# Two gated attentions with quantized and routed FFNs: biases as columns spread by products, weighted values by tokens, a softmax from a turned second score product, and the last norm's scale downstream

## The chip, the cores and the metric

The kernel runs on the 8 NeuronCores of one Trainium2 chip. Each core computes 128 of the 1024 tokens (half of one of four sequences) and needs nothing from another core. The metric is the device time in microseconds of the slowest core. Engines are named as in the profile: PE is TensorE (PEld its weight loads), DVE is VectorE, ACT is ScalarE, POOL is GpSimd, SP is the queue of most transfers.

## The reference, cut to what matters

Four residual stages follow each other, each with a layer norm without weights in front and the tanh of a gate behind:

```
x = x + tanh(g_xattn[0]) * L0_xattn(layernorm(x), ctx)      # 16 heads of 16, 256 keys
x = x + tanh(g_ffn[0])   * L0_ffn(layernorm(x))             # ternary weights, int8 activations
x = x + tanh(g_xattn[1]) * L1_xattn(layernorm(x), ctx, mask)
x = x + tanh(g_ffn[1])   * L1_ffn(layernorm(x))             # 16 experts of 176, 6 chosen, one shared
```

Layer 0's attention: q = rms(x Wq + bq) * norm_q, k = rms(ctx Wk + bk) * norm_k (the weights and biases of the image branch), v = ctx Wv + bv; softmax over q k / 4, times v, and an output projection with bias. Layer 1's attention quantizes each token's input and each weight row of q and of the output projection to int8 (largest magnitude by 127), has plain k and v with biases, and adds a mask. The ternary FFN divides each weight matrix by the mean of its magnitudes and rounds to -1, 0, 1. The last stage routes by a sigmoid of the gate logits with a correction bias, in four groups of which two stay, takes six experts, and scales by 2.5; every expert is silu(g) * u times a down matrix.

## The kernel before, in words

It is written engine by engine: each engine has one list of instructions in program order, and semaphores with written-out counts join them. So what stands ahead of an instruction on its engine delays it. Tokens lie on the 128 partitions; the 256 channels are two chunks of 128 where they have to be contracted.

*Opening.* SP's queue carries the context, the key weights, the first two rows of biases and norm weights (each row broadcast over all partitions, L244), the gates and the value weights; ScalarE's queue carries x, the query weights and three further rows. VectorE computes the norm of x, with the square root by POOL (a power, L299). TensorE warms up with 32 products of the identity (keep_warm, L969), turns x, forms the keys in two halves (of_context, L954), the queries (L948) and the values. VectorE adds the key bias (L648), ScalarE squares, POOL takes the roots, VectorE applies root and norm weight (L657), and each of k and q is split in a high and a low part stacked beside each other in blocks of 64 columns (ks, qs), so that one pass of a fast product gives nearly f32 accuracy. TensorE turns those stacks (L990, L960) and ScalarE and VectorE copy them to KS and QS.

*Attention* (`attention`, for both layers). It goes by 8 pairs of heads. Scores of a pair are two products (L1025). In layer 0 VectorE takes the lowest of each row (scores are negated, L714), ScalarE takes exp with it as bias (L510), TensorE turns the four 128x128 blocks (L1035), VectorE or ScalarE copies them to pT (L707, L498), and `weighted` (L1046) multiplies: stationary is a head's 32 columns of values (with ones for the sum), moving are 128 tokens, so that the result has channels on partitions, four heads in four strips of the array. These results are copied (o_t, L734), turned back (L1076) and normalized (L743, L744). The output is turned (L960), copied, projected (L948) and added to x (L775). In layer 1 VectorE adds the mask while it takes the lowest (L721); the rest is the same.

*Beside it.* ScalarE sums the magnitudes of the ternary weights (L455) and later takes their signs (L461) after POOL rounded them (L320); VectorE finds the largest int8 weights of q and o (L764), POOL rounds them (int8_weights, four chunks of three instructions), TensorE turns them (weights_turned) and ScalarE copies them (L552, L554). POOL and ScalarE split the experts' weights in a high and a low part (`split`, L353 and L355, and `split_hi`, L576), VectorE does some of the low parts.

*Norms.* `quantized_norm` takes mean and variance, the largest deviation, waits for POOL's root, and then has three small steps, a scaling and a rounding (xq). TensorE turns xq, ScalarE copies it (turned_int8, L531). The last norm waits for the root before xn (L858).

*Experts.* A pipeline of nine blocks on TensorE: gate_up (L1181), turned_block (L960), down; ScalarE does the silus, VectorE the products with the routing weights.

At the end of layer 1's attention ScalarE's order is:

```
attention(1, lambda p: None)
preload(ACT.Sigmoid)
...
act.wait_ge(sem("ks_ps1"), 4)
split_hi(3)

turned_int8(3, 5)
```

## Time and profile before

| what | us |
|---|---|
| runs shown (three) | 116.0, 116.48, 118.76 |
| median | 116.48 |
| profiled execution | 116.45 |
| its span, core 6 (the slowest) | 114.6 |
| the other cores' spans | 111.4 to 114.5 |
| TensorE, VectorE, ScalarE, POOL busy | 100.3, 78.1, 72.8, 61.9 |

The profiled execution's time is what the metric measures; the span runs from the first to the last instruction of that core in the same execution. TensorE's busy time includes the products that only keep it warm (18.6 us). A busy share over the whole span says little here, as the stages have different limits; the timeline gives the order of the work, and an idle time in brackets names what ended it.

### The profile page before, as it was taken

What the parts mean: (1) busy time and instruction counts of PE and PEld (TensorE: products, weight loads), DVE (VectorE), ACT (ScalarE), POOL (GpSimd) and SP (SyncE); (2) the same over time, 40 slices, a digit from 0 to 9 for tenths busy, and PEclk for the clock granted to TensorE, in tenths of its full rate; (3) what the DMA queues carried; (4) which work ended last, traced back from release to release, by engine and by line L of the source; (5) the groups of instructions that cost most, each with busy time, mean ns of one, the idle gap of its engine ahead of it and who ended that gap; (6) DMA issues with size and microseconds to landing.
All of it is one profiled execution on the core that took longest, in us unless ns stands there. A gap on an engine that the chain in (4) does not pass through costs nothing.

```text
span 114.6 us, 2338 instructions; the slowest of 8 cores (111.4 to 114.6 us)
## 1 busy us (share of the span) xinstructions
PE 100.3 (88%) x842; PEld 85.7 (75%) x843; DVE 78.1 (68%) x216; ACT 72.8 (64%) x143; POOL 61.9 (54%) x69
## 2 busy tenths in 40 slices
PE   2989898889999798867789999688999999999990
PEld 2867697577678666855677768566999999999980
DVE  5312769988985959888589735556898557879231
ACT  2211665999999777893789779888255879321220
POOL 7700710050675796832799970534069999993000
PEclk9999999999999999999999999999988888888888
DMA  2799999999999999999910000000000000000001
GB/s 71 192 155 318 312 305 276 301 353 394 369 298 329 325 292 337 334 307 328 292 76 6 0 3 6 0 0 0 0 0 0 6 0 0 0 0 0 0 9 46
DMA packets 4332, 17.29 MB, mean 151 GB/s; under 512 B 864, under 2 KB 1376, under 8 KB 3040
## 3 DMA queue, kind: packets, MB, share of 16 engines
q1 hardware_dynamic: 3888, 16.35, 46.3%
q10 hardware_dynamic: 432, 0.79, 2.1%
q8 instruction: 7, 0.11, 0.4%
q14 instruction: 5, 0.04, 0.1%
HBM read 17.00 MB, written 0.13 MB: 150 GB/s over the span
## 4 chain that ended last, share of the span: by engine, by line
PE 58%; DVE 18%; ACT 8%; DMA 8%; issue 3%; SPq 1%; POOL 0%; DVEq 0%; ACTq 0%
PE ps L1181 26%; DMA w_all<-in_v_w 8%; PE ps L1046 7%; PE ps L1035 7%; PE ps L960 6%; ACT probs L510 3%; PE ps L1025 2%; PE ps L948 2%; PE ps L954 2%; PE ps L990 2%; DVE pT L804 1%; DVE small L631 1%; DVE small L807 1%; SPq L251 1%; DVE o_tok L744 1%
## 5 line engine op out<-in xcount | busy, mean ns | idle before, releaser
L355 POOL TENSOR_TENSOR moe_lo<-moe,moe_hi 128x704 fp32r<-128x704 f32 (+2 forms) x10 | 17.3, 1752 | 10.5 <-DVE small L926 5.5
L969 PE MATMUL ps<-ident_b 128*128 128x128 bf16 x260 | 18.6, 231 | 2.1 <-POOL ident_b L294 2.1
L969 PEld LDWEIGHTS ps<-ident_b 128*128 128x128 bf16 x260 | 17.0, 105 | 2.9 <-POOL ident_b L294 2.1
L1035 PE MATMUL ps<-ident,probs 128*128 128x128 f32 x64 | 10.4, 285 | 2.0 <-ACT probs L510 1.9
L1035 PEld LDWEIGHTS ps<-ident,probs 128*128 128x128 f32 x64 | 6.8, 142 | 4.9 <-ACT probs L510 2.2
L609 ACT CAST it_hi<-ps 128x384 fp32r<-128x384 f32 (+1 forms) x8 | 3.5, 452 | 10.7 <-PE ps L960 10.7
L1046 PE MATMUL ps<-pT,v_aug 128*32 128x128 f32 x128 | 10.1, 279 | 0.0
L954 PE MATMUL ps<-w_all,ctxT 128*128 128x256 f32 x32 | 9.4, 448 | 0.5 <-DMA w_all<-in_v_w 0.5
L299 POOL TENSOR_TENSOR small<-small,c_half 128x1 f32<-128x1 f32 x7 | 4.0, 579 | 10.3 <-DVE small L651 6.2
L707 DVE COPY pT<-ps 128x512 f32<-128x512 f32 x11 | 7.6, 688 | 2.3 <-PE ps L1035 2.1
L320 POOL TENSOR_SCALAR ffn_raw<-ffn_raw,small 128x2048 f32<-128x2048 f32 x3 | 5.9, 1974 | 5.6 <-DVE small L701 5.6
L954 PEld LDWEIGHTS ps<-w_all,ctxT 128*128 128x128 f32 x32 | 7.0, 225 | 2.2 <-DVE kn L648 0.9
L1181 PE MATMUL ps<-moe_lo,x_hi 128*128 128x352 f32 x32 | 8.4, 348 | 0.0
L907 DVE SCALAR_TENSOR_TENSOR probs<-ps,small,masked_s 128x176 f32<-128x176 f32 x16 | 5.6, 394 | 3.8 <-ACT masked_s L601 2.1
L420 ACT ACT_TABLE_LOAD x5 | 6.4, 1283 | 2.2 <-issue 2.1
L510 ACT ACTIVATE probs<-ps,nmin 128x256 f32<-128x256 f32 x16 | 6.7, 494 | 1.5 <-DVE nmin L714 1.4
L1046 PEld LDWEIGHTS ps<-pT,v_aug 128*32 128x32 f32 x128 | 5.8, 109 | 2.4 <-issue 1.2
L510 ACT ACTIVATE probs<-masked_s,nmin 128x256 f32<-128x256 f32 x16 | 6.9, 502 | 0.4 <-DVE nmin L721 0.4
L1181 PE MATMUL ps<-moe_hi,x_hi 128*128 128x352 f32 x24 | 7.0, 379 | 0.0
L1025 PE MATMUL ps<-KS,QS 128*128 128x256 f32 x32 | 6.8, 313 | 0.1
L917 DVE TENSOR_TENSOR it_lo<-ps,it_hi 128x384 fp32r<-128x384 f32 (+1 forms) x8 | 4.1, 523 | 3.7 <-ACT it_hi L609 3.7
L721 DVE CUSTOM_DVE_ANT_0 masked_s<-ps,neg_mask 128x256 f32<-128x256 f32 x16 | 6.0, 420 | 1.0 <-PE ps L1025 0.6
(220 smaller groups left out, 265.1 us busy)
## 6 DMA issues: line engine op xcount, KB each, us to landing
moe<-in_moe SPq DMA_DIRECT2D x4, 1088.0 KB, 18.8
ffn_raw<-in_moe SPq DMA_DIRECT2D x2, 1088.0 KB, 9.9
moe<-in_moe SPq DMA_DIRECT2D x2, 960.0 KB, 20.1
w_all<-in_moe SPq DMA_DIRECT2D x1, 1088.0 KB, 13.9
ffn_raw<-in_ffn_g SPq DMA_DIRECT2D x1, 1024.0 KB, 11.7
ffn_raw<-in_ffn_u SPq DMA_DIRECT2D x1, 1024.0 KB, 13.2
ffn_raw<-in_ffn_d SPq DMA_DIRECT2D x1, 1024.0 KB, 17.4
wide<-in_wide SPq DMA_DIRECT2D x1, 640.0 KB, 16.6
```

The lines of the kernel that those rows point to most:

```text
L355: ins = g.tensor_tensor(moe_lo[j][n], moe_raw[j][n], moe_hi[j][n], ALU.subtract)
L420: a.activation(dummy[:, 1:2], dummy[:, 0:1], func)
L510: ins = a.activation(probs[:, (p % 3) * 512 + h * S:(p % 3) * 512 + (h + 1) * S], src, ACT.Exp, scale=-1.0, bias=nmin[:, head:head + 1])
L707: v.tensor_copy(pT[:, (p % 2) * 512:(p % 2 + 1) * 512], bank(PT_BANK + p % 2)).then_inc(sem(f"pT_dve{layer}"), 1)
L721: ins = v.tensor_tensor_reduce(out=masked_s[:, (p % 2) * 512 + h * S:(p % 2) * 512 + (h + 1) * S], in0=ps[:, S_BANK + p % 3, h * S:(h + 1) ...
L954: ins = m.matmul(acc, ctxT[:, k * S + j * P:k * S + (j + 1) * P], w[name][:, k * D:(k + 1) * D], start=k == 0, stop=k == KC - 1)
L960: ins = m.transpose(dst[:, k * P:(k + 1) * P], src[:, k * P:(k + 1) * P], identity[:, :])
L969: m.matmul(bank(b, P), ident_b[:, :], ident_b[:, :], start=True, stop=True)
L1025: ins = m.matmul(ps[:, S_BANK + p % 3, h * S:(h + 1) * S], QS_h[:, p, h], KS[layer][:, p * S:(p + 1) * S], start=True, stop=True)
L1035: ins = m.transpose(ps[:, PT_BANK + p % 2, n * P:(n + 1) * P], probs[:, (p % 3) * 512 + n * P:(p % 3) * 512 + (n + 1) * P], ident[:, :])
L1046: ins = m.matmul(ps[at:at + VP, PV_BANK[quad], col:col + P], v_aug[layer][:, (j * NH + head) * VP:(j * NH + head + 1) * VP], pT[:, (p % 2) ...
L1181: ins = m.matmul(acc, lhs, rhs, start=first and i == 0, stop=last and i == len(terms) - 1)
```

## The change

- **Biases and norm weights of layer 0 as columns.** The five vectors come as a tensor of 10 columns (cols0, on ScalarE's queue between x and the query weights), no longer as broadcast rows. ScalarE scales the identity by the key bias's column; a product of ones with that diagonal (`spread`) puts the bias in all rows of the accumulator, and the key products add to it. POOL does the same for the query bias and for the product of both norm weights, which is now applied to q alone; these two rows are copied from PSUM (rows0). The value bias is added to the turned output (turned_outputs).
- **Opening.** TensorE's warming products read a tile that VectorE sets first, and there are 40. Keys are squared and split directly from PSUM; the norm's scale of x goes in with the query bias. All four groups of key stacks are turned before the queries.
- **Layer 0's softmax.** After the scores, the lowest of a row is written in a spare column of qs; TensorE turns that pair again (max_rows), a strip with the lowest values is copied into QS (highest, by ScalarE for one head and VectorE for the other), against a column of -1 in ks. A second score product with KS stationary gives scores with keys on partitions, already shifted (shifted_scores), and ScalarE's exp writes pT itself. The four turnings of probabilities and their copies go.
- **Weighted values by tokens**, in both layers: pT is stationary, 17 columns of values and ones are moving; the result has tokens on partitions. The copies o_t and their turnings go. In layer 0 the output is turned, biased and projected in two halves.
- **Sums and scales.** The sums of the first two ternary matrices are divided between ScalarE and VectorE, inside layer 0's attention. The largest int8 weights are found in two parts, the second behind norm 2; POOL's int8 chunks 2 and 3, TensorE's and ScalarE's weights_turned(1) move behind (or to the end of) layer 1's attention. The index table of the routing is summed behind layer 1's xq, and ScalarE makes two small tables of it.
- **Norms.** POOL gives eps times the square root, so that a quantized norm has one small step fewer before xq; the scale itself follows behind. The last norm only subtracts the mean; its scale goes into the sigmoid, the silus, the shared expert and the routing weights.

```diff
-WIDE = ["k0_b", "k0_norm", "q0_b", "q0_norm", "v0_b", "k1_b", "v1_b", "o0_b", "q1_b", "o1_b"]
-WARM_UP = 32
+COLS0 = ["k0_b", "q0_b", "k0_norm", "q0_norm", "v0_b"]
+WIDE = ["q0_b", "qk0_norm", "k1_b", "v1_b", "o0_b", "q1_b", "o1_b"]
+WARM_UP = 40
...
-            load_rows(sp, 0, 2, "rows_k0")
+            load(w["v0"], t["v0_w"], "v0")
             load(gates[:, :], t["gates"].partition_broadcast(P), "gates")
...
+            def root_scaled(n, eps):
+                root(es_x[n - 1], ve[n], "ln_var", "ln_root", nth=n + 1, power=1)
+                link(g.tensor_scalar(ve[n], ve[n], 1.0 / (eps * eps), 0.0, ALU.mult, ALU.add))
+                g.tensor_tensor(r127[n], ve[n], c_half[:, 0:1], ALU.pow).then_inc(sem("ln_rstd"), 1)
...
+            pool.wait_ge(sem("ld_cols0"), 16)
+            link(g.tensor_scalar(col0["q0_norm"], col0["q0_norm"], -HD ** -0.5, 0.0, ALU.mult, ALU.add))
+            link(g.tensor_tensor(col0["k0_norm"], col0["k0_norm"], col0["q0_norm"], ALU.mult))
+            for i, n in enumerate(("q0_b", "k0_norm")):
+                for k in range(KC):
+                    at = (KC * (i + 1) + k) * P
+                    ins = g.tensor_scalar(diag0[:, at:at + P], ident[:, :], col0[n][:, k:k + 1], 0.0, ALU.mult, ALU.add)
+            ins.then_inc(sem("diag0_q"), 1)
...
-            int8_weights((2,))
             pool.wait_ge(sem("f_hq1"), 1)
-            int8_weights((3,))
             pool.wait_ge(sem("ld_moe1"), 16)
             pool.wait_ge(sem("pv"), PAIRS)
             split(1, HI, (0, 1))
-            root(r127[2], ve[2], "q1_var", "q1_rstd")
+            root_scaled(2, Q8_EPS)
...
+            pool.wait_ge(sem("w8_scale"), 2)
+            int8_weights((2, 3))
...
-            root(r127[3], ve[3], "m_var", "m_rstd")
+            root(r127[3], ve[3], "ln_var", "ln_rstd", nth=4)
+            pool.wait_ge(sem("ln_rstd"), 4)
+            g.tensor_scalar(rstd25, r127[3], ROUTE_SCALE, 0.0, ALU.mult, ALU.add).then_inc(sem("rstd25"), 1)
...
+            act.wait_ge(sem("const"), 1)
+            act.wait_ge(sem("ld_cols0"), 16)
+            for k in range(KC):
+                ins = a.mul(diag0[:, k * P:(k + 1) * P], ident[:, :], col0["k0_b"][:, k:k + 1])
+            ins.then_inc(sem("diag0_k"), 1)
...
+            def highest(p):
+                act.wait_ge(sem("qm_ps"), p + 1)
+                a.copy(QS_h[96:P, p, 1], ps[96:P, MAX_BANK[p], 0:P]).then_inc(sem("qm_act"), 1)
+            def shifted_exp(p):
+                act.wait_ge(sem("pT_ps"), p + 1)
                 if p >= 2:
-                    act.wait_ge(sem("pv"), layer * PAIRS + p - 1)
-                a.copy(pT[:, (p % 2) * 512:(p % 2 + 1) * 512], bank(PT_BANK + p % 2)).then_inc(sem(f"pT_act{layer}"), 1)
-            def attention(layer, beside):
+                    act.wait_ge(sem("pv"), p - 1)
+                a.activation(pT[:, (p % 2) * 512:(p % 2 + 1) * 512], bank(SHIFTED_BANK[p % 2]), ACT.Exp, scale=-1.0).then_inc(sem("exp"), 1)
...
+                        evacuate(p - 1)
+                evacuate(PAIRS - 1)
+                weights_turned(1)
+            attention_0()
+            ternary_sign(0)
             weight_sum(2, "ffn_d")
             preload(ACT.Silu)
-            ternary_sign(0)
+            ternary_sign(1)
...
-            weights_turned(1)
-            query_hi(1)
+            act.wait_ge(sem("q_tok"), 1)
+            a.copy(qs_h[:, :, HD:2 * HD].bitcast(F32R), heads(q_tok)).then_inc(sem("q_stack1"), 1)
             query_stacks(1)
-            attention(1, lambda p: None)
+            attention_1()
...
+            act.wait_ge(sem("index"), 1)
+            a.activation(behind_e, index, ACT.Copy, bias=0.5 - TOP_K)
+            a.activation(behind_g, index[:, 0:NG], ACT.Copy, bias=0.5 - TOP_GROUPS).then_inc(sem("behind"), 1)
             act.wait_ge(sem("ks_ps1"), 4)
             split_hi(3)
...
+            a.activation(scores, bank(0, NE), ACT.Sigmoid, scale=r127[3]).then_inc(sem("scores"), 1)
...
+                lowest(0)
+                lowest(1)
+                highest(0)
+                turned_query_stacks(0, (1,))
                 for p in range(PAIRS):
...
+                    if p + 1 < PAIRS:
+                        highest(p + 1)
+                    if p + 2 < PAIRS:
+                        lowest(p + 2)
+                    if p in (1, 2, 4, 5):
+                        i = (1, 2, 4, 5).index(p)
+                        dve.wait_ge(sem("ld_ffn_g" if i < 2 else "ld_ffn_u"), 16)
+                        v.tensor_reduce(wsum[:, 2 * i:2 * i + 1], ffn_raw[:, 2 * i * PIECE:(2 * i + 1) * PIECE], AX.X, ALU.add,
+                                        apply_absolute_value=True).then_inc(sem("wsum_dve"), 1)
+                    if p == 6:
+                        weight_scales(0)
+                weight_scales(1)
+                weights_range(0)
+                normalize(0, 0, QUADS - 1)
+                turned_outputs(0)
+                normalize(0, QUADS - 1, QUADS)
...
+            def weights_range(x):
+                part = slice(2 * x, 2 * x + 2)
                 dve.wait_ge(sem("ld_l1"), 16)
...
+                link(v.tensor_reduce(wam[:, part], raw_l1[:, 2 * x * D:2 * (x + 1) * D].rearrange("p (c n) -> p c n", c=2),
+                                     AX.X, ALU.max, apply_absolute_value=True))
+                link(v.tensor_scalar(w8s[:, part], wam[:, part], 1.0 / 127.0, Q8_EPS, ALU.mult, ALU.max))
+                v.reciprocal(w8r[:, part], w8s[:, part]).then_inc(sem("w8_scale"), 1)
...
-                dve.wait_ge(sem(f"{stage}_rstd"), 1)
-                link(v.tensor_scalar(s_x[n - 1], dm[n - 1], r127[n], eps, ALU.mult, eps_op))
-                link(v.reciprocal(rs_x[n - 1], s_x[n - 1]))
-                link(v.tensor_scalar(rr_x[n - 1], rs_x[n - 1], r127[n], 127.0, ALU.mult, ALU.mult))
+                dve.wait_ge(sem("ln_root"), n)
+                link(v.tensor_scalar(rs_x[n - 1], dm[n - 1], 1.0 / 127.0, es_x[n - 1], ALU.mult, eps_op))
+                link(v.reciprocal(rr_x[n - 1], rs_x[n - 1]))
                 link(v.tensor_scalar(rounded[:, 0:D], xd[:, :], rr_x[n - 1], ROUND, ALU.mult, ALU.add))
                 v.tensor_scalar(xq[:, :], rounded[:, 0:D], ROUND, None, ALU.subtract).then_inc(sem("xq"), 1)
-            quantized_norm(1, "f", FFN_EPS, ALU.add)
+                dve.wait_ge(sem("ln_rstd"), n + 1)
+                link(v.tensor_scalar(s_x[n - 1], rs_x[n - 1], r127[n], None, ALU.mult))
...
...
+            quantized_norm(2, Q8_EPS, ALU.max)
+            weights_range(1)
+            dve.wait_ge(sem("q_ps"), 2)
...
             v.tensor_scalar(xq[:, :], rounded[:, 0:D], ROUND, None, ALU.subtract).then_inc(sem("xq"), 1)
+            v.tensor_reduce(index, tri_raw.rearrange("p (e f) -> p f e", e=NE), AX.X, ALU.add).then_inc(sem("index"), 1)
             dve.wait_ge(sem("o1_ps"), 1)
...
-            variance(3, "m_var", 1.0)
-            dve.wait_ge(sem("m_rstd"), 1)
-            v.tensor_scalar(xn[:, :], X[:, :], mv[3][:, 0:1], r127[3], ALU.subtract, ALU.mult).then_inc(sem("xn_m"), 1)
+            link(v.bn_stats(st[3], X[:, :]))
+            link(v.bn_aggr(mv[3], st[3]))
+            v.tensor_scalar(xn[:, :], X[:, :], mv[3][:, 0:1], None, ALU.subtract).then_inc(sem("xn_m"), 1)
+            v.tensor_scalar(ve[3], mv[3][:, 1:2], LN_EPS, 1.0, ALU.add, ALU.mult).then_inc(sem("ln_var"), 1)
...
+            def spread(acc, first, count):
+                return m.matmul(acc, ones[:, :], diag0[:, first * D:(first + count) * D], start=True, stop=count > 1)
...
+            pe.wait_ge(sem("warm"), 1)
+            for _ in range(WARM_UP):
+                m.matmul(bank(4, P), hq[:, 0:P], hq[:, 0:P], start=True, stop=True)
+            pe.wait_ge(sem("diag0_k"), 1)
+            for j in range(HALVES):
+                spread(bank(K0_BANK[j], D), 0, 1)
...
+            def weighted(layer, p):
+                for h in range(2):
+                    for j in range(HALVES):
+                        head = 2 * p + h
+                        block = h * HALVES + j if layer else j * 2 + h
+                        ins = m.matmul(ps[:, PV_BANK[head // 4], head * VP:head * VP + HD + 1],
+                                       pT[:, (p % 2) * 512 + block * P:(p % 2) * 512 + (block + 1) * P],
+                                       v_aug[layer][:, (j * NH + head) * VP:(j * NH + head) * VP + HD + 1],
+                                       start=j == 0, stop=j == HALVES - 1)
+                ins.then_inc(sem("pv"), 1)
...
+                def shifted_scores(p):
+                    pe.wait_ge(sem("qm_act"), p + 1)
+                    pe.wait_ge(sem("qm_dve"), p + 1)
+                    if p == 1:
+                        pe.wait_ge(sem("KS0_act"), 4)
+                    if p >= 2:
+                        pe.wait_ge(sem("exp"), p - 1)
+                    for j in range(HALVES):
+                        ins = m.matmul(ps[:, SHIFTED_BANK[p % 2], j * 2 * P:(j + 1) * 2 * P], KS[0][:, p * S + j * P:p * S + (j + 1) * P],
+                                       QS[:, p * 2 * P:(p + 1) * 2 * P], start=True, stop=True)
+                    ins.then_inc(sem("pT_ps"), 1)
...
+                scores(0, 0)
+                scores(0, 1)
+                query_stacks(0, 1)
+                max_rows(0)
+                of_context("v0", ps[:, KV_BANK, D:2 * D], 1).then_inc(sem("v0_ps"), 1)
+                shifted_scores(0)
+                scores(0, 2)
+                for p in range(PAIRS - 1):
+                    max_rows(p + 1)
+                    if p + 3 < PAIRS:
+                        scores(0, p + 3)
+                    if p >= 1:
+                        weighted_0(p - 1)
+                    shifted_scores(p + 1)
+                    if p == 5:
+                        weight_sum(0)
+                    if p == 6:
+                        weight_sum(1)
+                weighted_0(PAIRS - 2)
+                turned_output(0)
+                weighted_0(PAIRS - 1)
+                projected_output(0)
+                keep_warm(4, 3)
+                turned_output(1)
+                keep_warm(4, 3)
+                projected_output(1).then_inc(sem("o0_ps"), 1)
...
+                wait_evac(pe, PAIRS - 1)
+                weighted(1, PAIRS - 1)
+                weights_turned(1)
```

## Rows read from the trace of the kernel before

**Rows 1.** The page, part 4: shares of the span in the chain, by line.

```profile
PE ps L1181 26%; DMA w_all<-in_v_w 8%; PE ps L1046 7%; PE ps L1035 7%; PE ps L960 6%; ACT probs L510 3%; PE ps L1025 2%; PE ps L948 2%; PE ps L954 2%; PE ps L990 2%; DVE pT L804 1%; DVE small L631 1%; DVE small L807 1%; SPq L251 1%; DVE o_tok L744 1%
```

**Rows 2.** Timeline, opening: start us, us, engine, line, operation, count, idle before and releaser.

```profile
2.09 3.59 PE L969 MATMUL ps<-ident_b 128*128 128x128 bf16 x32 [2.09 <-POOL ident_b L294]
...
6.70 3.70 PE L954 MATMUL ps<-w_all,ctxT 128*128 128x256 f32 x8
...
10.56 0.76 DVE L648 TENSOR_TENSOR kn<-ps,wide 128x256 f32<-128x256 f32 x2 [4.39 <-DMA wide<-in_wide]
...
17.72 0.96 PE L1025 MATMUL ps<-KS,QS 128*128 128x256 f32 x6
```

**Rows 3.** Timeline of TensorE, layer 0, one pair step and the next.

```profile
26.05 0.65 PE L1035 MATMUL ps<-ident,probs 128*128 128x128 f32 x4
26.46 0.48 PE L1025 MATMUL ps<-KS,QS 128*128 128x256 f32 x2
26.88 0.63 PE L1046 MATMUL ps<-pT,v_aug 128*32 128x128 f32 x8
27.44 0.39 PE L1002 MATMUL ps<-small,ones 128*128 128x4 f32 x2
27.68 0.63 PE L1035 MATMUL ps<-ident,probs 128*128 128x128 f32 x4
```

**Rows 4.** Timeline of TensorE, the gate product and what follows it.

```profile
77.66 0.62 PE L948 MATMUL ps<-gate_w,turned 128*128 128x16 f32 x4 [0.46 <-ACT turned L591]
78.12 1.73 PE L1181 MATMUL ps<-moe,turned 128*128 128x352 f32 x5
```

**Rows 5.** Timeline, the end of layer 0's attention.

```profile
30.30 1.27 DVE L764 TENSOR_REDUCE small<-raw_l 128x2 f32<-128x512 f32 x2
...
32.25 0.29 DVE L734 COPY o_t<-ps 128x128 f32<-128x128 f32 x1
...
34.53 1.10 PE L948 MATMUL ps<-w_all,turned 128*128 128x256 f32 x4 [0.16 <-DVE turned L771]
...
35.67 0.48 DVE L775 SCALAR_TENSOR_TENSOR X<-ps,gates,Xb 128x256 f32<-128x256 f32 x1 [1.29 <-PE ps L948]
```

**Rows 6.** Timeline of ScalarE ahead of the first quantized product.

```profile
35.51 1.28 ACT L420 ACT_TABLE_LOAD   x1
...
36.92 1.99 ACT L461 ACTIVATE ffn_w<-ffn_raw,small 128x2048 bf16<-128x2048 f32 x1
...
39.60 0.37 ACT L531 COPY xqT<-ps 128x256 bf16<-128x256 bf16 x1 [0.70 <-PE ps L960]
```

**Rows 7.** Timeline, from layer 1's last weighted values to the experts' input.

```profile
69.16 0.63 PE L1046 MATMUL ps<-pT,v_aug 128*32 128x128 f32 x8
...
70.24 2.18 ACT L576 CAST moe_hi<-moe 128x704 fp32r<-128x704 f32 x3
...
70.35 1.73 PE L969 MATMUL ps<-ident_b 128*128 128x128 bf16 x28
...
72.28 0.29 DVE L849 TENSOR_SCALAR xq<-masked_s 128x256 bf16<-128x256 f32 x1
...
72.95 0.37 ACT L531 COPY xqT<-ps 128x256 bf16<-128x256 bf16 x1 [0.54 <-PE ps L960]
...
75.31 1.46 ACT L576 CAST moe_hi_gu<-moe 128x704 fp32r<-128x704 f32 x2
...
76.29 0.41 DVE L858 TENSOR_SCALAR xn<-X,small 128x256 f32<-128x256 f32 x1 [0.67 <-POOL small L299]
...
77.23 0.37 ACT L591 COPY turned<-ps 128x256 f32<-128x256 f32 x1 [0.46 <-PE ps L960]
```

**Rows 8.** Timeline, around layer 1's query.

```profile
51.78 0.58 DVE L831 TENSOR_REDUCE small<-tri_raw 128x16 f32<-128x256 f32 x1
...
51.92 0.29 PE L960 MATMUL ps<-ident_b,xq 128*128 128x128 bf16 x2 [1.37 <-DVE xq L787]
...
53.81 0.58 ACT L552 COPY l1w<-ps 128x512 bf16<-128x512 bf16 x1 [1.20 <-PE ps L1135]
```

499 lines of the change are left out of this document (236 added, 263 removed).

## Prediction, made before the change was run

> **What bounds the kernel now.** I read the page first. Core 6, the slowest, spans 114.6 us and the profiled execution took 116.45, so 1.85 lie around the span; the median of the runs shown is 116.48, so the sum below, made against 116.45, stands for the median too. The chain of waits by line [rows 1] shall be read as: a quarter is the experts' products (L1181), which the change does not shorten; the rest is a thread through the two attentions and the small steps between them. Then I read the timeline along that thread.
>
> In the opening TensorE has its key products early, but VectorE adds the key bias only at 10.56, with 4.39 us idle before it that end with the transfer of the bias rows; the first score products of layer 0 start at 17.72 [rows 2]. In each attention TensorE is the bound. One pair step [rows 3] goes: four transposes from 26.05, two score products from 26.46, the weighted values from 26.88 to 27.44; 1.39 us. At the end of layer 1 the thread is VectorE to L849 (72.28), TensorE, then ScalarE's copy at 72.95; ScalarE had just finished the three casts L576 that began at 70.24, so the casts were free [rows 7].
>
> **The opening.** The bias rows no longer come by a broadcast transfer; the key bias becomes a diagonal, spread by full products. The start of the thread becomes the key weights' landing (the products began at 6.70) and TensorE's speed. The 32 warming matmuls took 3.59 us and the eight key instructions 3.70 [rows 2], that is 0.46 each; of the same eight, the later, fast ones take about half: four of 256 columns end 1.10 after their start in layer 0's projection [rows 5]. The granted clock is written as full there, but the durations are those of 1.2 GHz. The change warms from about 1.0 instead of 2.09, and for longer, so I expect the faster level before the key products are through. Four spreading instructions for the keys (1.0 to 1.8) lie before the landing. End of key products: about 9.2 (8.6 to 11). From there to the first scores: square 0.5, mean 0.2, root 0.6, row copy 0.6, q product and its sum 1.0 and 0.5, two more VectorE passes, the square root again, two stack passes, four transposes and their copies: together 6.5, where before 10.56 to 17.72 took 7.16; two groups of key transposes (eight instructions at 0.10) no longer stand between. First scores at 15.7 to 15.8: a gain of 1.9 (0.5 to 2.7). The four POOL diagonals and ScalarE's two are covered by the wait for the key weights; if cols0 landed late they would cost what it is late.
>
> **Layer 0's attention.** Softmax no longer needs transposed probabilities: removed are 4 transposes (0.41) and a copy per pair. Added: one transpose (0.10), two more score products, and the weighted values change sides: 8 instructions, each loading 128x128 of f32 weights for 17 columns. Rows before have no such product in this loop; the nearest are the gate product, whose four instructions start at 77.66 and give way at 78.12 [rows 4], 0.115 each, and the sum with four columns, 27.44 to 27.68, 0.12 each [rows 3]; from below the f32 transposes, 0.10 each. I take 0.112, so 0.9 per pair (0.82 to 0.96) in place of 0.56. Two scores cost 0.27 where nothing follows with another shape: six took 0.96 with the drain of the last [rows 2]. Step: 0.10+0.27+0.27+0.90 = 1.55 against 1.39. ScalarE has a small copy (0.3, by L734's 0.29 [rows 5]) and an exp over 512 columns (0.66, by L552's 0.58 [rows 8] for a copy), VectorE a small copy and a reduction of such a tile (0.64, half of L764 [rows 5]); in four steps each also sums a piece of 512 columns, 0.7 to 0.9. Both are about covered by 1.55. The start costs about 1.4 beside the work (lowest, transpose, copies, exp in a row), with half of the value product (four instructions, 0.98) moved in. From first scores to the end of pair 6's shifted scores: 13.5.
>
> Then the tail. On VectorE, weight_scales(1) (0.5) and weights_range(0), a reduction of 0.64 (half of the 1.27 of L764) with two small ones (0.18 each, more for the first), now stand before normalize (0.6) [rows 5]: o_tok comes about 2.5 after the sum's product, TensorE has only 0.9 of pair 6 to do and waits 1.6 to 1.75 before it may do pair 7. Queued behind that wait are turned_output(0), pair 7 and all the rest of TensorE. End of pair 7: 17.15 after the first scores, against 14.4 before (17.72 to about 32.13, just ahead of L734): +2.75. After it the copy of o_t with its transpose (0.75), half of the projection (0.5) and half of the turned copy go: X began 3.5 after, and will 2.05 after [rows 5]: -1.45. The first quantized norm loses one scalar step on VectorE: -0.25. The copy xqT, at 39.60, moves by -1.9+2.75-1.45-0.25 = -0.85. ScalarE comes close behind: from the rounded gate weights (POOL 2.0 after pair 6's scales), two signs and a sum of 2.0 each and the table load of 1.28 [rows 6], it is free about 38.4, and xqT is wanted at 38.7. So if TensorE's wait of 1.7 went away, only 0.3 of it would be won.
>
> **Between the layers.** Norm 2 loses the same 0.25, but weights_range(1) (1.2) takes the place of the index work in front of q (0.58 [rows 8] and two small ones, 1.1), and ScalarE's two copies for the output weights (0.58 [rows 8] and a little less) leave the query path: in all -0.25. POOL's int8 work on chunks 2 and 3 (2.7) goes behind the first splits: POOL ends its splits near 71, wanted at 72.66 or later, cost 0. The second root on POOL and the f_scale behind it lie under the transposes and products of the FFN; uncovered, 0.9.
>
> **Layer 1's attention.** Only the weighted values change: a step is 0.41+0.27+0.90 = 1.58 for 1.39 [rows 3]; seven steps of +0.17 to +0.19, the last pair +0.2: +1.4 (0.8 to 2.0).
>
> **Layer 1's end.** Here is the largest term. The weighted values end at W, 69.8 before (69.16 plus 0.63), and xqT started at W+3.15 [rows 7]. VectorE gets shorter: xq at about W+1.9 instead of W+2.8. But look at ScalarE's order: after pair 7's evacuation it must wait for TensorE's turned output weights (W+0.9), copy twice (to W+1.75), load the sigmoid table (to W+3.2; before, this lay under pair 7), wait for index, which VectorE issues behind xq and which takes 0.58 [rows 8], write behind_e and behind_g (0.35), and cast three pieces for split_hi(3), 2.18. All of that is queued ahead of xqT: W+5.65. That is +2.5, where the casts had been free. Even without the tables the row order gives xq+0.6+0.35+2.2, W+5.05.
>
> The last norm's scale is taken out of the way of xn (0.82: POOL's root and hand-overs [rows 7]). ScalarE however still has split_hi(4) and two pieces of split_hi(5) after xqT, to 75.31+1.46 = 76.77, and only then takes the copy that stood at 77.23. So 0.45 of the 0.82 is won. The scale as an operand in the silu, the products and comb costs nothing that I can see: same instructions. Experts: unchanged.
>
> **The sum:** -0.85-0.25+1.4+2.5-0.45 = +2.35, so 116.45+2.35 = **118.8**.
>
> **Rivals.** (A) *TensorE's clock falls in the new wait.* After 28 warming matmuls TensorE would idle about 3.5 us for xqT; so far its idle of 1.37 ahead of L960 at 51.92 [rows 8] is the longest that I found after the opening, and the 28 warming matmuls at 70.35 [rows 7] still go at the fast level. In the opening the slow level outlasted the first 32. The 46 warming matmuls behind the output product would then take 0.11 instead of 0.06 each at least for a part: 5.0 for 2.7, of which about 0.9 is covered; +1.5, so 120.3. The Trainium skill, TensorE: Matmul & The Clock Gate, section "HAM oscillation", says that long idle gaps bring the half clock back; by that rule this case would happen on some cores. Chance 0.2.
>
> (B) *The 17-column products are cheap* (the other side). If weight loading hid, eight would take what warming matmuls take, 28 in 1.73 [rows 7], 0.06 each: 0.5 per pair, both layers' steps fall to about 1.17, near ScalarE's 1.15. That is 0.4 in about 14 steps, -5.7: 113.1. It decides below some 0.08 each. The same TensorE page, section "Back-to-back issue gap", puts 1 to 64 columns at about 60 cycles, 25 ns, which would give this case or more. The gate product speaks against: same shape, same types, 0.115. Chance 0.07.
>
> (C) *The opening gives all it can and attention 0 hides its waits:* keys done at 8.6, scores 0.7 earlier, 0.10 per weighted instruction (-0.1 a step, 15 steps, of which ScalarE's order behind layer 0 lets 1.2 through). Then 118.8-0.7-1.2 = 116.9. Chance 0.25.
>
> (D) The forecast itself: 0.48.
>
> A measurement of this kernel can tell about 2%, 2.3 us, from no change, so 118.8 sits right on that bound: half of (D) falls within 2%. Slower: 0.24+0.2, about 0.45; same: 0.24+0.25, 0.48; faster 0.07. Range: from (C) at 116.9, a little lower for the opening's own bound, to (A) with 0.12 per weighted instruction, 120.3+0.5: 116.7 to 120.9.
>
> **What would show it.** First scores near 15.8; the weighted instructions in steps of about 0.11; TensorE idle for 1.7 ahead of turned_output(0); in layer 1 the step 1.58; and above all ScalarE's xqT starting some 5.6 after the last weighted product with casts directly before it, VectorE and TensorE idle. I am wrong if that copy comes before the casts end, or if the two attentions are no longer than before.

## The result, and the profile after

The changed kernel takes **128.45 us** (median of four runs, 127.55 to 135.43) where the kernel before, on the same chip, takes 116.67. The ratio is 1.088, with a 95% interval of 1.067 to 1.108: slower. The prediction was 118.8 in a range of 116.7 to 120.9, so it is wrong by 9.65 us, and the truth lies outside the range. In some executions the chip is in a slower state; they are left out of every ratio here, the times are medians of all executions, and where no ratio is given too few were left for one.

The profiled execution took 127.55 us. Its page (core 5) begins so; the row PEclk is the granted clock of TensorE in 40 equal slices:

```profile
span 125.8 us, 2269 instructions; the slowest of 8 cores (122.2 to 125.8 us)
...
PE   6579988999998998978478999948899999996991
PEld 6557776999998785868367999838779999995980
...
PEclk9977999955555589999999999686799999999999
...
POOL moe_lo L373 14%; PE ps L1088 13%; PE ps L1018 6%; PE ps L1000 5%; PE ps L1280 5%; DMA cols<-in_cols 4%; PE ps L1164 3%; PE ps L1079 3%; PE ps L1117 3%; PE ps L994 3%; PE ps L1011 3%; PE ps L1006 2%; PE ps L1194 2%; PE ps L1044 2%; PE ps L1107 1%
```

The last line is the chain of waits by line. The weighted values (L1088) now hold 13% of it, and DMA cols<-in_cols stands in it with 4%. GpSimd's 14% at L373 lie in the experts, from 97 us on, whose length hardly changed (last line of the table below). The row PEclk says more: six slices of about 3.1 us stand at 5, in and just behind the attention of layer 0, where TensorE (row PE) is busy nine tenths and more in all slices but one. That is the level of 1.2 GHz, not 2.4, in one of the busiest parts of the kernel.

**Where the time went.** I cut each core's profile at the same instructions, and take the median over the eight cores (us):

| stretch | before | changed | core 5 of the changed | forecast of the difference |
|---|---|---|---|---|
| start to first scores of layer 0 | 17.43 | 17.85 | 17.94 | -1.9 |
| to X after layer 0 | 17.95 | 21.64 | 26.16 | +1.3 |
| X to the first xqT | 3.94 | 4.61 | 4.35 | -0.25 |
| to the first scores of layer 1 | 16.77 | 16.68 | 16.22 | -0.25 |
| to the third xqT | 16.58 | 22.21 | 20.27 | +3.9 |
| to the copy of the turned xn | 4.28 | 5.27 | 5.26 | -0.45 |
| to the last accumulated output | 32.59 | 32.94 | 32.92 | 0 |

The attention of layer 0 lost 3.7 on the median core and 8.2 on the slowest; layer 1 and its end 5.6 and 3.7; the opening gave nothing. One thing makes the rows add up to more than the times do: in the profiled execution of the kernel before, cores 6 and 7 took some 2.2 us longer than the others for the last stretch, at a granted clock of 0.81, and core 6 was the slowest. So 10.9 us lie between the two profiled executions, where the rows of core 5 differ from the medians before by 13.6.

**Layer 0's clock.** Two stretches of the changed kernel by windows (columns: length; busy time and instructions of PE, PEld, DVE, ACT, POOL; granted clock; DMA share; GB/s), on core 5:

```profile
24.00:30.00 6.00, 6.00 (x34) 6.00 (x32) 3.79 (x9) 3.47 (x9) 0.00 (x0) 0.55 0.93 231
30.00:36.00 6.00, 6.00 (x30) 6.00 (x30) 2.75 (x8) 2.63 (x8) 0.78 (x1) 0.50 1.00 345
```

The kernel before, core 5, as busy and at full clock:

```profile
24.00:30.00 6.00, 6.00 (x64) 4.30 (x58) 5.42 (x13) 6.00 (x15) 0.91 (x2) 1.00 0.88 204
```

The timeline of TensorE in the changed kernel, core 5 (start, length, idle time before in brackets):

```profile
22.14 0.33 PE L1107 MATMUL ps<-ident,qs 128*128 128x128 f32 x1 [0.20 <-DVE qs L733]
22.24 0.47 PE L1079 MATMUL ps<-KS,QS 128*128 128x256 f32 x2
22.55 0.96 PE L1088 MATMUL ps<-v_aug,pT 128*128 128x17 f32 x8
23.36 0.48 PE L1117 MATMUL ps<-QS,KS 128*128 128x256 f32 x2
23.68 0.27 PE L1107 MATMUL ps<-ident,qs 128*128 128x128 f32 x1
...
24.03 1.16 PE L1088 MATMUL ps<-v_aug,pT 128*128 128x17 f32 x8
25.02 0.77 PE L1117 MATMUL ps<-QS,KS 128*128 128x256 f32 x2
...
28.37 0.41 PE L1107 MATMUL ps<-ident,qs 128*128 128x128 f32 x1
28.44 0.78 PE L1079 MATMUL ps<-KS,QS 128*128 128x256 f32 x2
29.01 1.72 PE L1088 MATMUL ps<-v_aug,pT 128*128 128x17 f32 x8
30.57 0.78 PE L1117 MATMUL ps<-QS,KS 128*128 128x256 f32 x2
31.14 0.41 PE L1107 MATMUL ps<-ident,qs 128*128 128x128 f32 x1
```

A pair step goes from one L1107 to the next: 22.14 to 23.68 is 1.54, the 1.55 of the forecast. From 28.37 to 31.14 it is 2.77. Between lie no idle times: the level fell at 24.6, inside the group that starts at 24.03. On the seven other cores it fell later, at 29.5 to 32.5, on each of them still ahead of TensorE's wait for the first turned output, and with no idle time over 0.21 since the first scores. Between 30 and 36 us all eight cores show 0.50 to 0.71. Before, the stretch as busy has PEld busy 4.30 of 6.00 us instead of 6.00.

**The opening**, ScalarE and then TensorE of core 5:

```profile
6.43 0.69 ACT L449 ACTIVATE diag<-ident,cols 128x128 f32<-128x128 f32 x2 [2.79 <-DMA cols<-in_cols]
9.36 0.37 ACT L453 COPY turned<-ps 128x256 f32<-128x256 f32 x1 [2.23 <-PE ps L1011]
11.06 0.39 ACT L456 ACTIVATE masked_s<-ps 128x256 f32<-128x256 f32 x1 [1.33 <-PE ps L1000]
```

```profile
9.12 2.82 PE L1000 MATMUL ps<-w_all,ctxT 128*128 128x256 f32 x8
```

The diagonals could not be made before 6.43, TensorE spreads them from 7.17, turns xn, and starts the eight key products at 9.12 (6.70 before, [rows 2]), in 2.82 us at a partly low clock. First squares at 11.06, where the end of the key products was expected at 9.2 (8.6 to 11).

**Layer 1's end**, ScalarE of core 5:

```profile
80.27 0.59 ACT L585 COPY l1w<-ps 128x512 bf16<-128x512 bf16 x1 [2.30 <-PE ps L1233]
80.75 0.48 ACT L587 ACTIVATE sw_row<-ps,gates 128x256 f32<-128x256 f32 x1
81.25 1.28 ACT L441 ACT_TABLE_LOAD   x1
...
82.65 0.20 ACT L614 ACTIVATE small<-small 128x16 f32<-128x16 f32 x1
82.76 0.19 ACT L615 ACTIVATE small<-small 128x4 f32<-128x4 f32 x1
82.85 2.17 ACT L609 CAST moe_hi<-moe 128x704 fp32r<-128x704 f32 x3
84.94 0.36 ACT L564 COPY xqT<-ps 128x256 bf16<-128x256 bf16 x1
85.20 2.19 ACT L609 CAST moe_hi<-moe 128x704 fp32r<-128x704 f32 x3
```

and TensorE:

```profile
77.78 1.31 PE L1088 MATMUL ps<-v_aug,pT 128*128 128x17 f32 x10
...
80.02 2.99 PE L1018 MATMUL ps<-ident_b 128*128 128x128 bf16 x28
...
85.35 0.39 PE L994 MATMUL ps<-l1w,xqT 128*128 128x256 bf16 x2 [2.22 <-ACT xqT L564]
85.58 4.36 PE L1018 MATMUL ps<-ident_b 128*128 128x128 bf16 x46
89.77 0.39 PE L1011 MATMUL ps<-ident,xn 128*128 128x128 f32 x2
```

The weighted values end at W = 79.09 and xqT starts at W+5.85 (W+5.73 to W+6.09 on the eight cores), with the queue that was foretold ahead of it. The 46 warming products take 4.36, 0.095 each where 28 took 1.73 before [rows 7], and the turning of xn waits for their end, though xn was written from 87.86.

### The profile page after: what moved, and what is told of

Its sections match the earlier page's. It is cut to its first block, busy times and chain, and to the rows that moved or that the text cites. A ratio compares the mean times of both kernels' runs of the same rounds, so it can differ in the third digit from the quotient of the medians.

```text
span 125.8 us, 2269 instructions; the slowest of 8 cores (122.2 to 125.8 us)
## 1 busy us (share of the span) xinstructions
PE 109.4 (87%) x797; PEld 99.2 (79%) x797; DVE 76.5 (61%) x214; ACT 73.9 (59%) x144; POOL 65.8 (52%) x83
## 4 chain that ended last, share of the span: by engine, by line
PE 51%; DVE 16%; POOL 14%; ACT 7%; DMA 4%; issue 4%; POOLq 1%; ACTq 0%; DVEq 0%
POOL moe_lo L373 14%; PE ps L1088 13%; PE ps L1018 6%; PE ps L1000 5%; PE ps L1280 5%; DMA cols<-in_cols 4%; PE ps L1164 3%; PE ps L1079 3%; PE ps L1117 3%; PE ps L994 3%; PE ps L1011 3%; PE ps L1006 2%; PE ps L1194 2%; PE ps L1044 2%; PE ps L1107 1%
## 5 line engine op out<-in xcount | busy, mean ns | idle before, releaser
L373 POOL TENSOR_TENSOR moe_lo<-moe,moe_hi 128x704 fp32r<-128x704 f32 (+2 forms) x10 | 17.3, 1752 | 13.0 <-DVE small L972 6.5
L1088 PEld LDWEIGHTS ps<-v_aug,pT 128*128 128x128 f32 x128 | 20.9, 247 | 0.1
L1088 PE MATMUL ps<-v_aug,pT 128*128 128x17 f32 x128 | 20.4, 296 | 0.0
L1018 PE MATMUL ps<-ident_b 128*128 128x128 bf16 x184 | 15.5, 252 | 0.0
L1018 PEld LDWEIGHTS ps<-ident_b 128*128 128x128 bf16 x184 | 14.4, 117 | 1.1 <-issue 0.6
L1280 PE MATMUL ps<-moe_lo,x_hi 128*128 128x352 f32 x32 | 7.7, 322 | 0.0
L638 ACT ACTIVATE masked_s<-ps,small 128x352 f32<-128x352 f32 x9 | 5.0, 554 | 4.3 <-PE ps L1280 4.3
L371 POOL TENSOR_SCALAR moe_hi<-moe 128x704 fp32r<-128x704 f32 (+2 forms) x6 | 4.5, 761 | 4.0 <-DVE qs L879 2.2
L485 ACT ACTIVATE ffn_w<-ffn_raw,small 128x2048 bf16<-128x2048 f32 x3 | 6.0, 1996 | 0.2 <-POOL ffn_raw L337 0.2
L1079 PEld LDWEIGHTS ps<-KS,QS 128*128 128x128 f32 x32 | 5.1, 207 | 1.1 <-DVE QS L715 1.1
L1280 PE MATMUL ps<-moe_hi,x_lo 128*128 128x352 f32 x24 | 5.8, 323 | 0.0
```

The source lines that it names most:

```text
L373: ins = g.tensor_tensor(moe_lo[j][n], moe_raw[j][n], moe_hi[j][n], ALU.subtract)
L485: a.activation(ffn_w[:, i * KC * F:(i + 1) * KC * F], ffn_raw[:, i * KC * F:(i + 1) * KC * F], ACT.Sign, bias=minus_round).then_inc(sem(f" ...
L1018: m.matmul(bank(b, P), ident_b[:, :], ident_b[:, :], start=True, stop=True)
L1079: ins = m.matmul(ps[:, S_BANK + p % (3 if layer else 2), h * S:(h + 1) * S], QS_h[:, p, h], KS[layer][:, p * S:(p + 1) * S], start=True, s ...
L1088: ins = m.matmul(ps[:, PV_BANK[head // 4], head * VP:head * VP + HD + 1], pT[:, (p % 2) * 512 + block * P:(p % 2) * 512 + (block + 1) * P] ...
L1280: ins = m.matmul(acc, lhs, rhs, start=first and i == 0, stop=last and i == len(terms) - 1)
```

## The experiments

All but e4 are edits of the changed kernel. The edits are shown shortened: a line in words stands for the code that does it. Two theories ran through them: **T1**, the weighted products by tokens (a new 128x128 weight load for 17 columns) bring the low clock; **T2**, TensorE's new waits bring it.

**e1_cols32**: the moving matrix is 32 columns wide; 15 of them are not used.

```
-  ps[:, bank, head*VP : head*VP+HD+1]     v_aug[..., : +HD+1]
+  ps[:, bank, head*VP : (head+1)*VP]      v_aug[..., : +VP]
```

> The changed kernel, but the weighted values move all 32 columns that a head has in v_aug instead of 17, in both layers; the weight loads, their number and every wait stay. Theory 1 (the clock falls because these products move few columns while the next weights load): the same step, but more columns moved in it, so the granted clock in the loop of layer 0 stays high on more cores; the slowest core's x behind layer 0 comes at 38 or earlier instead of 44.1, the time falls from 127.6 to 121-124. Theory 2 (the clock falls because TensorE waits, at the start of the loop and ahead of the first turned output): no wait is changed, so the same low stretches and 126-129. If the products themselves cost by their columns, a step of 8 goes from 0.90 to over 1.0.

125.33 us, ratio 1.075 (1.060 to 1.089), between the two forecasts. On each core the clock falls somewhere from 29.3 to 35.1 us. In this one profile no core lost it as early as core 5 of the changed kernel (24.6), but nearly twice the columns alone do not hold it.

**e2_warm6**: in layer 0, `keep_warm(6, 2)` ahead of each pair's weighted products.

> The changed kernel with six warming products of 128 columns (0.056 each at the fast level) ahead of each pair's weighted values in layer 0 only. Theory 1: the loop keeps the fast clock on all cores, a step goes from 1.55 to about 1.9 instead of 2.77 at the slow level, and x behind layer 0 comes at about 40 on every core, none at 44; time 123-126. Theory 2: the warming products fill no wait of the tail, the clock falls as before and the loop only becomes longer: 129-131. In either theory the low stretch at the end of layer 1's attention stays.

126.82 us (126.64 to 127.25), slower than the 123 to 126 of theory 1. Through the loop of the pairs the clock is 1.00 on all eight cores. It falls behind it, during TensorE's wait of 0.94 for the first turned output on three cores (at 32.6 to 33.4) and at the end of the layer on the others (37.5 to 38.8); in 58:64, on most cores, and at the end of layer 1 it is low as in the changed kernel. So the warming products hold the clock in the loop, but a step costs 1.88 with them: from first scores to X it takes 21.39 (median) for 21.64, and 23.05 instead of 26.16 on the slowest core.

**e3_w8_early**: the int8 work on layer 1's output weights at its old places on all four engines (ScalarE's copies ahead of layer 1's attention, the group thresholds behind xqT).

```
   (ScalarE)
-  weights_turned(1)          # last in layer 1's attention, ahead of the third xqT
...
+  weights_turned(1)          # behind turned_int8(2, 6), ahead of that attention
```

> The changed kernel with the output's int8 weights back where they were before the change (POOL's chunks 2 and 3, the turned weights on TensorE, ScalarE's two copies ahead of layer 1's query), and with ScalarE's two routing tables behind the copy xqT of layer 1's output instead of ahead of the casts L609. My prediction's largest term says that ScalarE's order delays that copy: it then starts about 2.7 to 3 after the last weighted product instead of 5.8, and the experts' input comes about 2.5 to 3 earlier; time 127.6 - 2.8 = 124.8. Rival: TensorE's low clock there (46 warming products in 4.4) sets the time, so most of the 3 us is not won: 126.5 or more.

125.81 us (123.06 to 126.45), where 124.8 was expected. The third xqT comes 17.43 after the first scores of layer 1 (median), 16.80 on the best core, against 22.21. Part of that is the clock, which was low at 58:64 in the changed kernel and is at 1.00 on all cores here; the part of the order is read behind W. On core 3, at full clock there, the weighted values end at 73.42:

```profile
73.73 2.17 ACT L610 CAST moe_hi<-moe 128x704 fp32r<-128x704 f32 x3
75.81 0.36 ACT L564 COPY xqT<-ps 128x256 bf16<-128x256 bf16 x1
```

That is W+2.38 (2.38 to 3.24 on the eight cores), against W+5.73 or more: the largest term of the forecast is confirmed by its removal. So the order costs some 3.4, more than the 2.7 seen against the kernel before (W+3.15), because the way behind W became 0.8 shorter by the same change (no copy and turning of o_t). The low clock in layer 0 stays, and the time from X to xqT too.

**e4_tokens_alone**: the kernel before, with nothing but the weighted values by tokens, in both layers.

```
-  matmul(ps[at:at+VP, ...], v_aug[...], pT[...])          # 128 columns
+  matmul(ps[:, ...], pT[...], v_aug[..., :HD+1])          # 17 columns, no o_t, no turning back
```

> The kernel before with one part of the change alone: weighted values by tokens in both layers (8 instructions of 17 columns for a pair, o_t and its turnings gone). Everything else is as before. Theory 1: the clock falls in a part of one or both attentions; each pair step is 1.58 for 1.39 at the fast clock and about 2.8 at the slow one; +1.4 per layer minus 0.75 each for the gone copies, plus 2 to 6 for the clock: 119-124. Theory 2 (waits, which come with other parts): clock stays, 117.5-118.5.

126.49 us: five executions of 126.32 to 126.93 and one of 121.27. Even that one is 4.2 above the slowest of seven executions of the kernel before in the same session (117.11). In the profiled one, of 126.6, the cores differ so much that they are compared one by one. First core 3, then core 5, in the same two windows:

```profile
24.00:30.00 6.00, 6.00 (x58) 6.00 (x58) 4.87 (x11) 5.63 (x14) 0.54 (x1) 1.00 0.97 231
30.00:36.00 6.00, 5.84 (x56) 5.50 (x56) 3.92 (x14) 5.62 (x7) 4.99 (x6) 1.00 0.99 332
```

```profile
24.00:30.00 6.00, 6.00 (x34) 6.00 (x33) 3.50 (x6) 3.96 (x12) 0.00 (x0) 0.55 1.04 331
30.00:36.00 6.00, 6.00 (x31) 6.00 (x32) 2.01 (x7) 2.49 (x4) 2.35 (x2) 0.50 1.01 328
```

One program, one execution: core 3 needs 18.25 from the first scores to X, nearly as the old form (17.95), core 5 needs 27.42. From 24 to 30 both are busy without a break, and on core 5 the last idle time ahead of the fall (24.6) was 0.20, at 22.7. Three of the eight cores lost the clock in layer 0 (from 24.6, 32.6 and 34.3), five did not. Which core is the slow one changes from execution to execution, but in five of six there is one of 124.5 or more, at a mean granted clock of 0.89. The metric is the slowest core, so the kernel pays for it. No other part of the change is needed for this.

**e5_channels**: the changed kernel with the weighted values by channels again, with e3's edit and e6's order.

The copies o_t and their turnings come back with it; five warming products stand at the end of layer 1's attention, and of layer 0's tail four have another place.

> The changed kernel with the values weighted by channels again (the matrix of the moving operand 128 columns wide, four heads' outputs stacked, then turned with a copy and a transpose, as in the kernel before), the output weights' int8 work at its old places as in e3_w8_early, and the three ready quads of layer 0 normalized ahead of weight_scales(1). Theory 1, the 17-column products are what lowers TensorE's clock in the attention of layer 0: the granted clock stays at 1.00 from 24 to 40 us on every core, X after layer 0 is written at 36.5 to 38.0 on all cores (37.2 to 42.3 with tokens in e3_w8_early), and the kernel takes 118 to 121 us (e3_w8_early: 125.8). Theory 2, the waits of TensorE at the end of layer 0 and the second score product's steps lower it, whatever the shape of the weighted products: the clock still falls on several cores between 30 and 42 us and the time stays at 124 to 127.

117.87 us, ratio 1.018 (1.006 to 1.031). All eight cores stand at 1.00 from 18 to 42 us and from first scores to X they need 19.22 to 19.25, a spread of 0.03 where the changed kernel has 4.5. Core 3, the slowest:

```profile
24.00:30.00 6.00, 5.81 (x51) 3.90 (x52) 5.36 (x12) 5.05 (x15) 0.00 (x0) 1.00 1.04 350
30.00:36.00 6.00, 4.97 (x44) 3.15 (x43) 4.58 (x18) 4.45 (x9) 2.36 (x3) 1.00 1.01 334
```

TensorE is idle more than in the changed kernel, and keeps its clock. e3 and e6 show that the two other edits don't do this alone. T1 stands in this form, that the products by tokens bring the fall; T2 falls for the loop of layer 0.

The 19.24 has a second lesson: at full clock and with the old products, layer 0 still needs 1.3 more than before (17.95). A step takes 1.43, or 1.63 where VectorE sums a piece, though TensorE has only 1.20 to do by the forecast's own terms. VectorE of core 3 in one such step:

```profile
24.77 0.28 DVE L746 CAST QS<-ps 32x128 fp32r<-32x128 f32 x1
25.09 0.69 DVE L741 TENSOR_REDUCE qs<-ps 128x2 fp32r<-128x512 f32 x1
25.69 0.68 DVE L760 TENSOR_REDUCE small<-ffn_raw 128x1 f32<-128x512 f32 x1
26.40 0.28 DVE L746 CAST QS<-ps 32x128 fp32r<-32x128 f32 x1
```

It is busy throughout, so it sets these steps. With the weighted values by tokens at full clock (core 0 of the changed kernel) the steps with scores take 1.53 to 1.63: in this loop most of what the new products cost on TensorE lay under VectorE's work.

**e6_tail**: VectorE normalizes the three ready quads ahead of `weight_scales(1)`; `weights_range(0)` goes behind the turned outputs.

> The changed kernel with VectorE normalizing the three ready quads of layer 0 ahead of weight_scales(1), and weights_range(0) behind the turned outputs; all else as changed. Theory 1 (the products' shape): the wait of TensorE before the first turned output falls from about 1.7 us to under 0.5, X after layer 0 comes 1 to 1.5 us earlier on a core at full clock, but the clock falls in layer 0 as before this edit, and the time is 126 to 128. Theory 2 (this wait is what the clock falls in): the clock stays at 1.00 until 38 us on most cores, and the time is 122 to 125.

128.52 us, ratio 1.095 (1.082 to 1.107). On all cores the turned output (L1188) now starts with no idle time ahead of it; first scores to X takes 20.74 (median), 0.9 less. But the clock falls on every core at 28.7 to 30.8, and in 30:36 all cores stand at 0.50 to 0.56. Core 5:

```profile
30.00:36.00 6.00, 5.98 (x32) 5.29 (x30) 2.60 (x11) 5.06 (x5) 4.02 (x6) 0.50 0.98 345
```

The wait was real, and not the cause.

**e7_cols_first**: the columns' load issued ahead of that of X.

> The changed kernel with the load of the bias and scale columns issued ahead of that of X on ScalarE's queue. If the late landing of the columns (6.3 us) is what took the opening's gain: they land at about 5 us, the diagonals start there, the key products end at 10 to 10.5 instead of 11.9, and first scores come 1 to 1.5 us earlier (16.5 to 17 on the profiled core instead of 17.9), the time 127 to 128 if the clock behaves as before. If the landing takes 5.2 us because of its many short rows whatever its place: it lands at about 6.2 again and X no earlier, and nothing is gained.

124.77 us, ratio 1.083 (1.072 to 1.094). Neither side was quite right. The diagonals start at 3.8 to 4.4 on all cores (6.0 to 7.0 in the changed kernel), so the small rows don't take 5 us by themselves; but the statistics of X start at 4.9 to 7.45 instead of 4.1 to 5.1. The first scores come at 14.4 to 18.4, with a median of 15.53 against 17.85: most cores gain, and on the latest one (core 2) the gain of one load is the loss of the other.

**e8_scale_up**: the last norm's scale at xn again, as before.

> The changed kernel with the last norm's reciprocal deviation applied to xn on VectorE again, as before, and not at the sigmoid, the silus, the int8 input and the combining weights. If the scale as an operand costs on the routing and expert chain: the time from the copy of the turned xn to the combining weights goes from 7.45 us to 6.8, from that copy to the last accumulated output from about 33.0 to 32.3, and xn comes 0.5 later; in sum 0 to 0.3 us less. If it costs nothing: 0.4 to 0.5 us more than the changed kernel, by the root that is waited for again.

129.83 us (126.77 to 133.41). The low clock hides tenths, so nothing follows; e12 repeats it on quiet ground.

**e9_keys_first**: e5 with the key bias spread last in its banks.

```
-  wait diag0_k; spread(k bias, start); turn(xn); key products (accumulate)
+  turn(xn); key products (start); wait diag0_k; spread(k bias, accumulate)
```

> The kernel of e5_channels with TensorE's order in the opening changed: the turned xn and the eight key products first, the product that spreads the key bias last in each bank, so that only the bias and not the eight products waits for the columns and their diagonals. Theory 1, the opening's gain went to this wait: the key products start at about 7.0 as in the kernel before, the norms of k start at about 9.0 on all cores, first scores come at 15.0 to 16.0 on every core (15.0 to 18.55 in e5_channels), and the kernel takes 115.0 to 116.0 (e5_channels 117.9). Theory 2, the opening's time is set by the landing of X or of the context, or by the chain behind the keys: first scores stay at 16.5 to 18.5 on the late cores and the time at 117 to 118.5.

**115.51 us** against 116.24 of the kernel before, ratio 0.994 (0.987 to 1.002); e5 was 1.018. TensorE of core 3:

```profile
6.24 0.41 PE L1027 MATMUL ps<-ident,xn 128*128 128x128 f32 x2 [0.73 <-DVE xn L690]
6.48 1.89 PE L1016 MATMUL ps<-w_all,ctxT 128*128 128x256 f32 x8
8.21 1.89 PE L1022 MATMUL ps<-diag,ones 128*128 128x256 f32 x6
...
15.28 0.74 PE L1096 MATMUL ps<-KS,QS 128*128 128x256 f32 x4 [0.51 <-DVE QS L723]
```

The diagonals started at 6.43 here too, and now the key products don't wait for them: they are under way at 6.48 and at full clock. First scores at 14.28 to 15.79, median 15.34, against 17.30 in e5 and 17.43 before: the 1.9 of the forecast is there (2.1), once the order lets it through.

**e10_memset**: e9 with GpSimd's fill of layer 1's value tile (1.05 us) moved into its idle time in layer 0's attention.

> e9_keys_first with GpSimd's fill of layer 1's value tile moved from the end of layer 0 (beside VectorE's rounding of xq, which took 1.01 us in e5_channels against 0.35 in the kernel before) to the idle time of GpSimd in the attention of layer 0. If the two engines hold each other up: the rounding takes 0.3 to 0.35 again, from X to the first xqT passes 3.7 instead of 4.35, and the kernel gains 0.5 to 0.7 against e9_keys_first. If the long rounding has another cause, nothing changes.

115.65 us, ratio 0.995 (0.992 to 0.999). GpSimd and then VectorE of core 5 in e5:

```profile
36.96 1.05 POOL L363 MEMSET v_aug<- 128x1024 f32 x1
```

```profile
37.15 1.01 DVE L840 TENSOR_SCALAR xq<-masked_s 128x256 bf16<-128x256 f32 x1
38.08 0.20 DVE L842 TENSOR_SCALAR small<-small 128x1 f32<-128x1 f32 x1
```

and VectorE of the same core in e10:

```profile
38.01 0.47 DVE L840 TENSOR_SCALAR xq<-masked_s 128x256 bf16<-128x256 f32 x1
```

The rounding that began inside the fill ended just behind its end (38.16 and 38.01), and without it takes 0.47 (0.35 in the kernel before). The Trainium skill, SBUF — State Buffer, section "Who interferes with whom", says that VectorE in a two-port mode and GpSimd exclude each other for a whole instruction, the later one being blocked; the trace agrees. From X to xqT the median falls from 4.35 to 3.82. The time does not show it (115.65 for 115.51). A late core may hide it: in the profiled execution core 2 had its first scores at 17.86, the others at 15.3 to 16.2, and it was the slowest; that this is so in the other executions is not shown.

**e11_tokens_best**: weighted by tokens, with 32 columns, six warming products per pair, e3, e6, e9 and e10 together.

> The changed kernel, weighted by tokens, with all that helped or may help: key products first, the fill moved, the output weights' int8 work at its old places, the ready quads normalized first, 32 columns instead of 17, six warming products of 128 columns ahead of each pair's weighted products in layer 0. Theory 1, narrow products lower the clock, and warming between them can only partly make up: it stays 2 to 6 us behind e10_memset, at 117 to 121, with cores at 0.5 to 0.9 somewhere in layer 0 or 1. Theory 2, each of these alone was too little but together they fill what the clock asks for: the clock is 1.00 on all cores in both attentions and the time is within 1 us of e10_memset, 115 to 116.5.

116.64 us, ratio 1.003 (0.997 to 1.008), and 1.00 on all cores in all the windows looked at, in both attentions. Core 0:

```profile
24.00:30.00 6.00, 6.00 (x67) 5.89 (x65) 4.38 (x9) 4.04 (x11) 0.00 (x0) 1.00 0.94 209
30.00:36.00 6.00, 5.55 (x50) 4.97 (x50) 3.42 (x17) 4.50 (x4) 4.09 (x6) 1.00 1.01 343
```

Theory 2 of its expectation holds in so far as together they suffice; the time is 1.0 above e10, with intervals of the ratio that overlap. From first scores to X it takes 20.19, 0.95 more than by channels with the same order on VectorE; in layer 1, from the first scores to the third xqT, where nothing was warmed between pairs, 16.80 against 16.71.

**e12_scale_up_clean**: e10 with e8's edit.

> e10_memset with the last norm's reciprocal deviation applied at xn again, so that neither the sigmoid, the silus nor the combining weights take it; here no low clock hides the difference. If the operand costs on the chain of the experts: from the copy of the turned xn to the end 0.5 to 0.8 less than e10_memset, xn 0.5 later, in sum -0.3 to 0.1. If it costs nothing: 0.4 to 0.5 us more.

115.78 us against 115.65. All cores agree: from the copy of the turned xn to the last accumulated output 32.58 instead of 32.73, and ahead of it, from xqT to the copy, 4.27 instead of 3.92. The silu without a scale takes 0.45, with one 0.54. So this part of the change is worth 0.2 by the profile: it wins 0.35 and pays 0.15. The times themselves (0.13 apart) are too close to tell it.

## Why the prediction was wrong, step by step

**The opening, -1.9: missed.** The sentence "if cols0 landed late they would cost what it is late" had the mechanism and I gave it no size. The columns landed at 6.0 to 7.0, the spreading was ahead of the keys in TensorE's order, so the keys began 2.4 late and at a lower clock (2.82 instead of 1.89 for eight). e9 shows that this order took the gain: with it turned round, -2.1. The length of the work behind the keys was right: 6.4 from the first square to the first scores in e9 (8.84 to 15.28), the forecast had 6.5.

**Layer 0's attention, +1.3: the failed step.** The forecast priced every pair step at 1.55, that is at full clock, and put the fall of the clock in this loop at nothing; it took +3.7 on the median core and +8.2 on the slowest. At full clock the step is 1.54 for 1.55 (1.63 where VectorE's sum sets it, which by the forecast's own 0.3, 0.64 and 0.7 to 0.9 was not covered by 1.55), and eight weighted products give way after 0.81 to 0.89, at the low end of the 0.82 to 0.96 of the forecast. But the rows were those of a kernel that never lost the clock there. At the low level the step is 2.77. On core 5 four of the eight steps cost 1.2 more, a fifth a part of that, and the tail behind them is slower as well. TensorE's wait ahead of the first turned output was to be 1.6 to 1.75; it is 0.42 to 1.50, as pair 6's slower products fill part of it: 1.50 on core 1, where the clock fell last (32.5). e6 takes it away and wins 0.9. That e5 and e9 too need 1.3 more than the kernel before, with the old products, shows that the forecast's +1.3 was not made up of what it said.

**Rival A, the clock, had 0.2 and the wrong place.** It let the clock fall in a wait at the end of layer 1 and priced +1.5. There the fall did occur: 4.36 for the 46 warming products. But the costly fall is in layer 0, with TensorE busy 6.00 of 6.00 us, for which no term stood. The idle gaps by which I argued, with the Trainium skill's page TensorE: Matmul & The Clock Gate, section "HAM oscillation", do not explain this fall: that section has the clock fall in long idle gaps, and on core 5 the longest gap between the first scores and the fall was 0.20. The measurement decides. **Rival B**, cheap products, fell: 0.10 to 0.11 each, close to what the gate product had said [rows 4]. **Rival C** did not come: the opening gave nothing, and the attention got longer.

**X to xqT, -0.25: missed, +0.4 to +0.7.** One scalar step went, and a stall of 0.66 (1.01 for 0.35) came, 0.54 of it from GpSimd's fill that the change had moved from the opening to this place. I had followed every moved step on TensorE and ScalarE, but this one not on its neighbour.

**Between the layers, -0.25:** right within the clock's disturbance: -0.1 on the median, -0.55 on core 5, which was at full clock there.

**Layer 1's attention, +1.4:** +1.0 on core 5 (64.67 to 79.09, 14.42, against 13.43 before): the first steps are 1.52, the last three, without scores, 1.28. Elsewhere the low clock adds to it.

**Layer 1's end, +2.5: right.** W+5.85 for W+5.65 on core 5, with the queue as written (its clock was low for part of it, and on the cores with W+6.09 as well); e3 removes it.

**The last norm, -0.45:** -0.36 at full clock (3.92 in e10), +1.0 in the changed kernel, where the slow warming products stand ahead of the turning of xn.

**"The scale as an operand costs nothing":** 0.15, by e12.

Put together, on core 5 against the forecast's terms: 6.9 of the miss is layer 0's attention and 1.4 the last norm, the two stretches with the low clock; 2.4 is the opening, and 0.7 the way from X to xqT. The other rows are within 0.4 of theirs. These are rows of one execution, so they are sizes, not a sum to the tenth. The clock is thus the greater part, the order at layer 1's end was foreseen, and e9 (0.994 of the kernel before) shows what is left of the change with the old products and the orders of e3, e6 and e9: nothing gained that can be told from the noise.

**What stays open.** Which of e11's edits restore the clock: e2 shows that the warming products alone hold it in the loop of layer 0, e1 that 32 columns alone don't; the kernel of e11 without the warming, and that with 17 columns, were not tried. Nor do the runs say what in these products the clock answers to. The narrow moving matrix and the weight loads that fill PEld (5.7 to 6.00 of 6.00, against 3.9 to 4.4 by channels) go together in all of them; but from 24 to 30 us e4's core 3 has PEld at 6.00 and e11 at 5.9, at full clock, so the loads alone are no sufficient sign. Nor is the form of the products alone: in layer 1 the same products ran at full clock on most cores of the changed kernel from 65 to 75 us, and in e4 on all but one. Why one core loses the clock and another does not, in one execution of one program, is open. Also in e9, e10 and e12 one or two cores of eight lost it for a while between 33.5 and 38.1 us, behind layer 0's last weighted values, with products by channels; that cost 0.3 to 0.5 up to X.
